# Film gate and mask row on GpSimd, and the loop over the middle batches written out

**Profile.** One profiled execution on the slowest core, in us unless ns is written; L12 is line 12 of the kernel. 1 busy time (PEld: TensorE's weight loads), 2 busy tenths in 40 slices (PEclk: granted clock), 3 DMA queues, 4 the chain that ended last, 5 costly groups with the idle time before them and its releaser, 6 DMA issues.

```text
span 538.3 us, 7046 instructions
## 1 busy us (share of the span) xinstructions
PE 429.9 (80%) x2033; PEld 255.1 (47%) x2033; DVE 334.3 (62%) x776; ACT 275.4 (51%) x510; POOL 97.7 (18%) x220
## 2 busy tenths in 40 slices
PE   2848989997788999978779999699889987454843
PEld 0524635343435666635336566365355653142743
DVE  5368668575576877755378778656767741524643
ACT  3400557453458657562475657465736767142522
POOL 6980010000025210021051300110521012101000
PEclk9755889998998999979788999879889997856876
DMA  7697500560870044252800055147200000200001
GB/s 248 170 146 88 81 2 1 81 82 1 144 114 2 1 62 67 35 80 68 152 1 0 2 79 80 26 55 120 58 2 4 0 2 0 97 0 2 1 0 40
DMA packets 22329, 29.54 MB, mean 55 GB/s; under 512 B 3404, under 2 KB 12436, under 8 KB 22296
## 3 DMA queue, kind: packets, MB, share of 16 engines
q1 hardware_dynamic: 14640, 21.28, 25.4%
q10 hardware_dynamic: 7464, 7.87, 5.3%
q0 software_dynamic: 192, 0.01, 0.0%
HBM read 9.75 MB, written 2.10 MB: 22 GB/s over the span
## 4 chain that ended last, share of the span: by engine, by line
PE 42%; issue 27%; DVE 13%; POOL 8%; ACT 6%; DMA 2%; POOLq 0%; SPq 0%; DVEq 0%; ACTq 0%
PE w_ps L1066 13%; PE m_ps L1236 7%; PE y_ps L1264 6%; PE s_ps L1248 5%; PE w_ps L1089 4%; DVE negmax L991 3%; ACT zn L622 2%; DVE stats_last L745 2%; POOL at_lo L494 2%; PE m_ps L1066 1%; DMA k_stack<-qk_lo 1%; PE w_ps L1178 1%; POOL x_res L482 1%; DVE at_lo L881 1%; DVE yk L957 1%
## 5 line engine op out<-in xcount | busy, mean ns | idle before, releaser
L991 DVE TENSOR_REDUCE negmax<-m_ps 128x1 f32<-128x512 f32 x256 | 170.8, 684 | 112.6 <-PE m_ps L1236 111.9
L674 ACT ACTIVATE probs<-s_ps 128x512 f32<-128x512 f32 x256 | 148.0, 597 | 152.8 <-PE s_ps L1248 143.0
L1236 PE MATMUL m_ps<-k_stack,q_stack 96*128 96x512 f32 x256 | 127.6, 508 | 22.7 <-DVE negmax L991 15.2
L1248 PE MATMUL s_ps<-q_stack,k_stack 98*128 98x512 f32 x256 | 109.2, 430 | 14.4 <-ACT probs L674 10.1
L1236 PEld LDWEIGHTS m_ps<-k_stack,q_stack 96*128 96x128 f32 x256 | 53.2, 208 | 104.0 <-DVE negmax L991 74.0
L1264 PE MATMUL y_ps<-probs,v_aug 128*32 128x512 f32 x512 | 76.4, 666 | 0.0
L1248 PEld LDWEIGHTS s_ps<-q_stack,k_stack 98*128 98x128 f32 x256 | 51.3, 202 | 30.5 <-ACT probs L674 19.4
L427 POOL TENSOR_TENSOR newton_last<-rstd_last 128x4 f32<-128x4 f32 x27 | 5.4, 199 | 272.8 <-DVE rstd_last L761 271.4
L1089 PE MATMUL w_ps<-ident,zn 128*128 128x128 f32 x88 | 23.3, 373 | 26.7 <-ACT zn L622 24.4
L1089 PEld LDWEIGHTS w_ps<-ident,zn 128*128 128x128 f32 x88 | 14.5, 182 | 35.9 <-issue 26.2
L1066 PE MATMUL w_ps<-w_hi,at_hi 128*128 128x256 f32 (+1 forms) x76 | 25.6, 337 | 6.7 <-DVE at_lo L872 4.2
(11 more groups left out here) (242 smaller groups left out, 690.9 us busy)
## 6 DMA issues: line engine op xcount, KB each, us to landing
q_stack<-qk_hi SPq DMA_DIRECT2D x32, 128.0 KB
q_stack<-qk_lo SPq DMA_DIRECT2D x32, 128.0 KB
k_stack<-qk_hi SPq DMA_DIRECT2D x32, 128.0 KB
k_stack<-qk_lo SPq DMA_DIRECT2D x32, 128.0 KB
x_in<-in_x ACTq DMA_DIRECT2D x4, 512.0 KB, 5.7
x_res<-in_x ACTq DMA_DIRECT2D x4, 512.0 KB, 4.5
out<-x_res ACTq DMA_DIRECT2D x4, 512.0 KB, 3.0
embw<-in_L_cond_emb_w SPq DMA_DIRECT2D x1, 1024.0 KB, 7.6
```

The costliest lines, as they stand in the source:

```text
L674: act.activation(probs[:, k % 2, j, :], s_ps[j % 2][:, :], ACT.Exp).then_inc(S["exp"], 1)
L991: dve.tensor_reduce(negmax[:, g % 2, TT * j + t:TT * j + t + 1], m_ps[M_BANK[TT * h + t]][:, :], AX.X, ALU.max, negate=True).then_inc(S["m ...
L1236: pe.matmul(m_ps[M_BANK[TT * h + t]][:, :], qs[g][0:ROWS_SCORE, j, P * t:P * t + P], ks[g][0:ROWS_SCORE, j, :], start=True, stop=True).the ...
L1248: pe.matmul(s_ps[j % 2][:, :], ks[g][0:ROWS_SHIFTED, j, P * c:P * c + P], qs[g][0:ROWS_SHIFTED, j, :], start=True, stop=True).then_inc(S[" ...
```

**Starting point.**

- time, median of 3 (lowest to highest): 539.95 us (538.68 to 540.04)
- profiled execution, its own time: 540.0 us
- its span, mean granted PE clock: 538.3 us, 0.872
- busy: PE, PEld: 429.9 us (80%), 255.1 us (47%)
- busy: DVE, ACT, POOL: 334.3 (62%), 275.4 (51%), 97.7 (18%)
- chain that ended last, by engine: PE 42%, issue 27%, DVE 13%, POOL 8%, ACT 6%, DMA 2%

**Computes.**

```python
def layer0(x, emb, src_mask, ...):
    xn = layer_norm(x, norm_w, norm_b)
    q, k = heads(xn @ q_w + q_b), heads(xn @ k_w + k_b)
    att = einsum('bnhl,bmhl->bnmh', q, k)
    att = softmax(att + (1.0 - src_mask.reshape(B, 1, T, 1)) * -1000000.0, axis=2)
    v = heads((xn @ v_w + v_b) * src_mask[:, :, None])
    y = einsum('bnmh,bmhl->bnhl', att, v)
    return x + film(y, emb)

def layer1(x, emb, src_mask, ...):
    ...
    k = where(src_mask == 1, -inf, k); v = where(src_mask == 1, 0.0, v)
    q, k = softmax(q, axis=-1), softmax(k, axis=2)
    y = q @ (k^T v)      # by heads
    return x + film(y, emb)

def film(y, emb):
    scale, shift = split(silu(emb) @ emb_w + emb_b)
    h = layer_norm(y) * (1.0 + scale) + shift
    return silu(h) @ out_w + out_b
```

**Modification.** GpSimd computes the mask row, after step 5 instead of VectorE after step 3 and at the start after its own normalisation steps; SyncE waits for it at step 7. The film gate outside the tail becomes two operations of GpSimd, a product and a sum. The `Fori` becomes a Python loop, so batches 1 and 2 are written out with constant semaphore values.

```diff
-            fa_mm=2, fa_u=2, fa_t=2, fa_h=2, fa_hi=2, fa_lo=2,
-            fc_mm=2, fc_u=2, fc_t=2, fc_h=2, fc_hi=2, fc_lo=2,
+            fa_mm=2, fa_u=2, fa_t=2, fa_g=2, fa_h=2, fa_hi=2, fa_lo=2,
+            fc_mm=2, fc_u=2, fc_t=2, fc_g=2, fc_h=2, fc_hi=2, fc_lo=2,
...
-            with eng.Fori(1, B - 1) as b:
+            for b in range(1, B - 1):
                 for k in range(H):
                     step(b, k, False, False)
...   (sync, step)
                     sp.wait_ge(S["m_red"], at("m_red", b, TT * h + 1))
+                    if k == 7:
+                        sp.wait_ge(S["mrow_lo"], at("mrow_lo", b + 1, 1))
...   (gpsimd, piece)
+                if name in ("film_a", "film_c") and not in_tail:
+                    f = "f" + name[-1]
+                    pool.wait_ge(S[f + "_t"], at(f + "_t", b, n + 1))
+                    pool.tensor_tensor(film_h[:, n, :], film_h[:, n, :], film_u[n][:, :], ALU.mult)\
+                        .then_inc(S[f + "_g"], 1)
+                    pool.wait_ge(S[f + "_g"], at(f + "_g", b, n + 1))
+                    pool.tensor_tensor(film_h[:, n, :], film_h[:, n, :], film_u[n][:, :], ALU.add)\
+                        .then_inc(S[f + "_h"], 1)
...
+            def mask_row(b):
+                pool.wait_ge(S["mrow_in"], at("mrow_in", b, 16))
+                pool.tensor_scalar(mrow[:, :], mrow[:, :], -1.0, MASK_PENALTY, ALU.add, ALU.mult)\
+                    .then_inc(S["mrow_shift"], 1)
+                pool.wait_ge(S["mrow_shift"], at("mrow_shift", b, 1))
+                pool.tensor_copy(mrow_hi[:, :], mrow[:, :]).then_inc(S["mrow_hi"], 1)
+                pool.wait_ge(S["mrow_hi"], at("mrow_hi", b, 1))
+                pool.tensor_tensor(mrow_lo[:, :], mrow[:, :], mrow_hi[:, :].bitcast(F32), ALU.subtract)\
+                    .then_inc(S["mrow_lo"], 1)
...   (gpsimd, step)
+                if k == 5 and not last:
+                    mask_row(b + 1)
...   (gpsimd, start)
             piece("ls_next", 0, 0)
+            mask_row(0)
             pool.wait_ge(S["newton_next"], NEWTON)
...   (vector, piece)
-                elif name in ("film_a", "film_c"):
+                elif name in ("film_a", "film_c") and in_tail:
...   (vector: mask_row, its call after step 3 and its call at the start)
-            def mask_row(b):
-                ...
-                if k == 3 and not last:
-                    mask_row(b + 1)
...
-            mask_row(0)
```

**After the run.** The kernel now needs 2.0% more time.

| | before | after |
|---|---|---|
| median | 539.32 us (533.95 to 540.04) | 549.64 us (546.76 to 552.01) |
| span of the profiled execution | 538.3 us | 550.0 us |
| busy: DVE, ACT, POOL | 334.3, 275.4, 97.7 us | 322.7, 276.2, 136.8 us |
| mean granted PE clock | 0.872 | 0.853 |

The changed kernel takes 1.0203 times the time of the kernel before, interval 1.0145 to 1.0262: it is slower by about 2%, where 533 us were forecast.

A forecast was written before the change was run, and what follows sets the result against it. The prediction took the middle batches to be bound by how TensorE, VectorE and ScalarE interlock. Its terms (loop, first gate, second gate, mask row) summed as 540 - 7 + 2 - 1 - 1 = 533 us, range 527.5 to 538.

The forecast's parts named there:

- The written-out loop: At the loop's return between batches 1 and 2: TensorE's 5.35 us wait and 1.6 us of low clock go, about 7 us.
- The first layer's gate: First-layer gate on GpSimd, three times: at_hi and output product later, up to 4.5 us added, half given back, +2 us.
- half is given back by the earlier negmax and by slack: First-layer gate: of up to 4.5 us added, an estimated half returns through earlier negmax and slack, leaving +2 us.
- The second layer's gate: Second layer, where at_hi comes two places later: VectorE's relief is clear, about 1 us gained in all.
- The mask row: Four mask rows leave VectorE, and nothing ends on them elsewhere: about 1 us gained.
- The way to slower: ScalarE's gap after the store stays, due to store and stack-fill traffic; gates cost full 4.5 us: 544 us; slower 0.08.

**Why it came out slower.**

**The main cause.** The film gate became two operations of GpSimd, and they lengthened the way from tanh to the output product, twice in each of three batches. With both gates put back on VectorE and the rest of the change kept, the kernel took 538.4 us (0.9932 of before), against 549.6 us (1.0203) for the whole change; with the gates alone moved, and nothing else, 554.2 us (1.032). From the end of the second tanh of the first layer to the output product it took 3.7 us before and 5.3, 5.3 and 6.1 us after. With only the first layer's gate back on VectorE it took 541.8 us (1.008), so by the ratios the first layer's gate costs 1.2% and the second layer's 1.5%.

**How it costs.** GpSimd takes its operations in the program's order, so its at_lo, which the product needs, stands behind the gates: in batch 1 the first at_hi was ready at 173.67 us and at_lo started at 175.32. With the gates on VectorE and side work on tiles of the same size, read by nobody, ahead of at_lo on GpSimd, the kernel took 548.0 us (1.0193); with that work behind at_lo it took 532.7 us (0.9897). So side work that makes at_lo late brings nearly the whole loss, and GpSimd working beside VectorE elsewhere costs nothing. Two parts of this are not separated. Ahead of at_lo the side work also stretched some of VectorE's gates, to as much as 1.52 us from 0.69; in the first layer's steps of batches 1 and 2, where it did not, steps 3 and 4 were still 1.4 and 1.6 us longer than in the kernel with the loop alone written out. In the changed kernel the same steps were 3.8 and 2.5 us longer, and there ScalarE is held as well: 1.73 us before its second at_hi in batch 1, and 8.2 us in all waits for the gates. With the first layer's output product moved one place later, so that in batches 1 and 2 it no longer waits for at_lo, the changed kernel was no faster (1.0148, against 1.0203 with overlapping intervals). That speaks for two paths at once, the late at_lo and the late at_hi; how they share the loss is open.

**The written-out loop: expected 7 us, measured 2 us.** The forecast took TensorE's wait of 5.35 us behind ScalarE's gap of 7.67 us at the loop's return, and 1.6 us of low clock after it, off the sum. With the loop alone written out the kernel took 537.6 us, ratio 0.9963 (0.992 to 1.0006). The gap did go: probs start after 0.47 us where it was 7.67 us, though the store of the output is issued just ahead in either kernel. So it belonged to the loop's return, as the forecast said; that it is the fetch of instructions was not tried. The Trainium skill, "Runtime: NRT & Kernel Launch", section on instruction fetch mechanics, says that a taken branch to a page that is not held has to fetch it first; that agrees with the trace, where the gap exists only in kernels with the loop. The step that failed was to subtract the wait whole, as if all else kept its time. In the two traces the last step of batch 1, which held the gap, is 7.2 us shorter. Steps 0 to 3 of batch 2, behind it, are 2.3 us longer: ScalarE stood 6.16 us at the load of the next mask row for the fill of the last stack. With that load issued two steps later step 1 lost 4.1 us and step 2 gained 4.2 us. Steps 0 to 3 of batch 1, ahead of it, are 6.3 us longer: TensorE's clock was 0.50 from 146 to 150 us where it had been 1.00, and a copy of VectorE took 2.20 us in place of 0.16. That second part is no price of the loop as such. With the loop written out as well and idle side work behind at_lo, these steps took 26.8 us, as before. So how much a written-out loop gives hangs here on how other operations happen to meet, and why they met that way stays open.

**The first layer's gate: expected +2 us, as half of 4.5.** Measured by the ratios it cost 1.2%, some 7 us (1.0203 against 1.008 with this gate alone back). The delay itself was named rightly, down to the 1.6 us at at_hi (measured 1.73 in batch 1) and the 1.3 to 1.6 us at the product (measured 1.6, 1.6 and 2.3). The step that failed is "half is given back by the earlier negmax and by slack". Nothing was given back: steps 3 and 4 of the three batches are longer by 4.1, 2.6 and 3.7 us than in the kernel before, more than the delay itself (in batch 3 step 5 gave 1.3 us back), and by 3.8, 2.5 and 3.8 us than in the kernel with the loop alone written out. VectorE, relieved of the gate, only waited more for TensorE before its negmax: 128.5 us in the whole run, where it had been 111.9. In batch 1 a part of the reason shows in the clock: from 178 to 182 us TensorE ran at 0.50 in the changed kernel, at 1.00 with the gates back and at 0.97 with the loop alone written out, so the products of the step took 0.41 us each and not 0.28.

```profile
178.00:182.00 4.00, 4.00 (x17) 3.81 (x18) 1.69 (x4) 0.78 (x2) 0.00 (x0) 0.50 0.00 0
```

That row is of the changed kernel (columns: window, its length, busy time of PE, PEld, DVE, ACT and POOL, granted clock, DMA); the one below is of the kernel with the gates back.

```profile
178.00:182.00 4.00, 4.00 (x33) 3.47 (x35) 2.65 (x5) 1.33 (x3) 0.00 (x0) 1.00 0.02 4
```

**The second layer's gate: expected -1 us, measured a cost of 1.5%, some 8 us.** The forecast counted places between gate and at_hi (two) and saw slack. With only this gate on GpSimd the kernel took 541.8 us (1.008) against 538.4 us (0.9932) with none. The places were not enough: in that kernel ScalarE waited for this gate three times before at_hi, up to 1.5 us and 3.2 us in all. At the product there was little room as well: with the gate on VectorE at_lo ended 0.42 us before the product in batches 1 and 2 and 0.14 us before it in batch 3; on GpSimd the product starts 0.15 us after at_lo, 6.6 us after tanh in all three batches, where it was 5.7, 6.1 and 4.6 us. How these delays add up to the whole cost was not traced.

**The mask row: expected -1 us, measured nothing.** With it on GpSimd in addition to the written-out loop the ratio is 0.9932, without it 0.9963, within each other's intervals. VectorE's busy time fell by 11.6 us in the whole change and bought nothing that the times show.

**The way to slower** of the forecast, 544 us, needed the gap to stay. It went, and the gates still cost more than the 4.5 us that were put as their upper bound. What part of the 11 us between 538.4 and 549.6 (2.7% by the ratios, some 15 us) is the delay and what part is the clock and the passing on of delays was not separated. The products start later after their tanh by 6.4 us in sum over the six pairs of gates than in the trace with the gates back, and by 8.4 us than in that with the loop alone written out.

**What to carry to other kernels.**

Before an operation is moved to a slower engine, look at what already stands behind it in that engine's queue: the time of the new operations is added to all that stands behind them, and it lands on whoever waits for the last of it. An idle share of 82% on GpSimd said nothing here, since the output product stood close behind its at_lo, 0.14 us in the first layer and 0.14 to 0.43 us in the second. A gap that is taken away is worth its length only up to the next wait; read that wait from the trace, in the other engines' progress, before subtracting. And before two whole times are compared, look where in the traces the difference begins: part of it can lie ahead of the first thing that was changed.

**What the runs showed of the hardware.**

- A loop's return can stop one engine and not the others: ScalarE 7.67 us, while TensorE and VectorE went on until they lacked its probs. The loop returns once; the other kernel that keeps it, with the gates alone moved, has the gap as well, 7.66 us.
- A tiny copy can take as long as its neighbour. VectorE's film_now copy of 128x4, 0.16 us alone, took 2.20 us when it began 0.2 us after GpSimd's 2.37 us operation on x_res, and both ended within 0.03 us. Reductions from PSUM beside the same GpSimd operation kept 0.69 us. The Trainium skill, "SBUF — State Buffer", section "SBUF: two separate sides", describes the pair of ports that VectorE and GpSimd share as an exclusive lock held for a whole instruction; the copy agrees with it.
- VectorE's gate, which reads two tiles of SBUF, and GpSimd's operations take turns too. In the kernel with side work ahead of at_lo each of the six gates stretched beside GpSimd had begun during an operation of GpSimd and ended 0.55 us after that one ended, so it took 0.80 to 1.52 us as it had begun late or early; in the kernel before two gates beside x_res took 1.57 and 1.33 us, again with 0.55 us. Where the gate began first, by 0.04 us, it kept its 0.69 us and GpSimd's operation took 1.55 us, not 1.04:

```profile
172.10 0.69 DVE L898 SCALAR_TENSOR_TENSOR k_sb<-k_sb,yt_sb 128x512 f32<-128x512 f32 x1 [2.48 <-ACT k_sb L621]
172.14 1.55 POOL L504 TENSOR_TENSOR side<-side 128x512 f32<-128x512 f32 x1 [1.11 <-ACT k_sb L621]
...
242.71 1.36 POOL L506 TENSOR_TENSOR side<-side 128x512 f32<-128x512 f32 x1
243.10 1.52 DVE L898 SCALAR_TENSOR_TENSOR k_sb<-k_sb,yt_sb 128x512 f32<-128x512 f32 x1
```

- GpSimd's operation with two inputs on 128x512 took 1.27 us and VectorE's gate, which does both at once, 0.69 us; two for one make it 2.55 against 0.69. The at_lo subtraction, the same on both, took 1.27 us on GpSimd and 0.69 us on VectorE, which does it in the tail. The Trainium skill, "GPSIMD Engine Reference", section 4.1, puts such an operation at about twice VectorE's time; the rows agree for one operation (1.8 times).
